# Delta-rule layers: beta folded into the keys, v projected into the carried part's bank, inversion lanes in two buffers with their steps spread between VectorE's other operations

### What is the reference?

```python
def delta_rule(q, k, v, beta):
    def step(W, inp):
        qt, kt, vt, bt = inp
        wk = jnp.einsum('bhde,bhe->bhd', W, kt)
        v_new = bt * (vt - wk)
        W = W + jnp.einsum('bhd,bhe->bhde', v_new, kt)
        out = jnp.einsum('bhde,bhe->bhd', W, qt)
        return (W, out)
    W0 = jnp.zeros((bsz, H, D, D), dtype=q.dtype)
    _, outs = jax.lax.scan(step, W0, (q, k, v, beta))
    return outs

def fast_ff(x, ln_g, ln_b, slow_w, out_w):
    h = layer_norm(x, ln_g, ln_b)
    qkvb = jnp.einsum('sbi,oi->sbo', h, slow_w).reshape(slen, bsz, H, 3 * D + 1)
    q, k, v, beta = jnp.split(qkvb, [D, 2 * D, 3 * D], axis=-1)
    q = jax.nn.softmax(q, axis=-1)
    k = jax.nn.softmax(k, axis=-1)
    beta = jax.nn.sigmoid(beta)
    attn = delta_rule(q, k, v, beta)
    o = jnp.einsum('sbd,od->sbo', attn.reshape(slen, bsz, H * D), out_w)
    return x + o
```

### What was edited?

1. Beta is no longer multiplied into v. The keys times beta (kb, and kb turned) are used wherever the left factor of A, of the scores and of the state was a plain key, so u_new is divided by beta. The right-hand side is then v itself, less the carried part.
2. v is projected two stages later, just before it is used, straight into the banks of the solve (0 and 1). For chunk 1 the carried part is accumulated into the same bank by four matmuls over both heads of a pair against a block-diagonal state, and ScalarE copies the sum out. The turned keys are stored negated, so that subtractions become additions. VectorE's two products with beta and its subtraction of the carried part are gone, as are v_rows, k_first and the copy xs of the input.
3. The state is kept block-diagonal, written by two copies of ScalarE. The state's part of chunk 1's outputs takes four matmuls in place of eight.
4. lane_a, lane_x and lane_p have two buffers, a_t and some key and query buffers have three. The blocks of A are loaded into the lanes before the inverses are written out.
5. The 62 half steps of the inversion start at the head of the stage and are put singly between other operations of VectorE; TensorE's and ScalarE's lists are reordered (scores of chunk 0 and the products of A earlier).

```diff
-        lane_a = sb("lane_a", [2 * LANES_OF, BLOCK, BLOCK])
-        lane_x = sb("lane_x", [2 * LANES_OF, BLOCK // 2, BLOCK])
+        lane_a = [sb(f"lane_a{n}", [2 * LANES_OF, BLOCK, BLOCK]) for n in range(2)]
+        lane_x = [sb(f"lane_x{n}", [2 * LANES_OF, BLOCK // 2, BLOCK]) for n in range(2)]
...
-                pool.wait_ge(s["proj_v"], c + 2)
-                pool.tensor_copy(xs[:, :], k.xn[:, cols((b + 1) % B, L)]).then_inc(s["copied"], 1)
...
-                pool.wait_ge(s["x_out"], x_left)
-                pool.tensor_copy(lane_x[:, :, :].rearrange("p c i -> p (c i)"), unit).then_inc(s["unit"], 1)
+                pool.wait_ge(s["x_out"], max(b - 1, 0) * 32)
+                pool.tensor_copy(lane_x[par][:, :, :].rearrange("p c i -> p (c i)"), unit).then_inc(s["unit"], 1)
...
+                def project_v(u):
+
+                    if not substitutes:
+                        return
+                    if u == 0:
+                        pe.wait_ge(s["second"], outputs_before)
+                    else:
+                        pe.wait_ge(s["rest"], upto[0])
+                    mm = pe.matmul(bank[0:C, PROJ_V[u], :], chunk_of(b - 2, u), w[:, 2 * NH * D:3 * NH * D],
+                                   start=True, stop=u == 0, skip_group_check=u == 1)
+                    if u == 0:
+                        mm.then_inc(s["proj_v"], 1)
...
-                    pe.wait_ge(s["state"], batches)
+                    pe.wait_ge(s["state"], 2 * batches)
                     for p in range(NP):
-                        for r in range(2):
-                            mm = pe.matmul(bank[:, (SOLVE, REST)[r], p * D:(p + 1) * D], kb_t[par][1][half(r), p, :],
-                                           state[half(r), p, :], start=True, stop=True)
+                        mm = pe.matmul(bank[0:C, PROJ_V[1], p * 128:(p + 1) * 128], k_t_last[(b - 2) % 3][:, p, 0:C],
+                                       state[:, p, :, :], start=False, stop=p == NP - 1, skip_group_check=True)
                     mm.then_inc(s["carried_sum"], 1)
...
                     for p in range(NP):
-                        for r in range(2):
-                            pe.matmul(dst(p, r), state[half(r), p, :], q_t[par][1][half(r), p, :],
-                                      start=p == 0, stop=False, skip_group_check=True)
+                        pe.matmul(bank[:, OUT, p * 128:(p + 1) * 128], state[:, p, :, :], q_t_last[(b - 2) % 3][:, p, :],
+                                  start=p == 0, stop=False, skip_group_check=True)
...
                 def copy_v(u):
-                    if prepares:
-                        act.wait_ge(s["proj_v"], c + u + 1)
-                        act.wait_ge(s["rhs"], max(c + u - 1, 0))
-                        act.activation(v_rows[u][:, :, :], heads(bank[0:C, PROJ_V[u], :]), ACT.Copy)\
-                            .then_inc(s["v"], 1)
+                    if substitutes:
+                        if u == 0:
+                            act.wait_ge(s["proj_v"], batches)
+                        else:
+                            act.wait_ge(s["carried_sum"], batches)
+                        act.activation(rhs[u][0:C], heads(bank[0:C, PROJ_V[u], :]), ACT.Copy).then_inc(s["rhs"], 1)
...
-                def right_hand_side(u):
-                    if prepares:
-                        dve.wait_ge(s["v"], c + u + 1)
-                        if substitutes:
-                            dve.wait_ge(s["second_sum"], upto[u])
-                        dve.tensor_tensor(rhs[par][u][0:C], v_rows[u][:, :, :], wide(beta[:, u]), ALU.mult)\
-                            .then_inc(s["rhs"], 1)
...
                 maximum("k", 0)
+                go_on(0, 1)
                 shift("k", 0)
+                go_on(1, 2)
                 maximum("k", 1)
+                go_on(2, 3)
                 shift("k", 1)
+                go_on(3, 4)
...
-                go_on(0, 6)
+                go_on(9, 15)
                 sums("q", 0)
+                go_on(15, 16)
                 inverse_sums("q", 0)
-                go_on(6, 10)
+                go_on(16, 24)
                 rest(0)
-                go_on(10, 12)
+                go_on(24, 28)
                 sums("q", 1)
+                go_on(28, 29)
                 inverse_sums("q", 1)
-                go_on(12, 14)
-                if substitutes:
-                    v = rhs[par][1][:, :, :].rearrange("p (n r) d -> p r n d", r=2)
-                    dve.wait_ge(s["carried_sum"], batches)
-                    dve.tensor_tensor(v, v, bank[:, 0:2, 0:NP * D].rearrange("p r (n d) -> p r n d", n=NP),
-                                      ALU.subtract).then_inc(s["carried"], 1)
-                go_on(14, 20)
+                go_on(29, 46)
                 rest(1)
-                go_on(20, BLOCK - 1)
-                right_hand_side(0)
-                right_hand_side(1)
-                mask_qk(0)
-                mask_qk(1)
+                go_on(46, 57)
+                mask_qk(0, 0)
+                go_on(57, 58)
+                mask_qk(0, 1)
+                go_on(58, 2 * BLOCK - 2)
+                mask_qk(1, 0)
+                mask_qk(1, 1)
```

More of the change, by code:

```diff
@@ L1556, in fast_weights @@
         u_new = per("u_new", [128, NH, D])
-        state = sb("state", [128, NP, D])
+        state = sb("state", [128, NP, 2, D])
         out_t = sb("out_t", [128, NP, L])
@@ L1585, in fast_weights @@
             "first_sum", "first", "rest_sum", "rest", "second_sum", "second",
-            "state_sum", "state", "carried_sum", "carried", "out_sum", "out_t", "projected", "added")}
+            "state_sum", "state", "carried_sum", "out_sum", "out_t", "projected", "added")}
         product = [sem(f"product{j}") for j in range(BLOCK - 1)]
@@ L1614, in stage @@
                         sp.dma_start(a_dram[g].rearrange("n j i -> j n i"),
-                                     a_t[par][rows_of(g), :, :, :, rows_of(g)].rearrange("j u r p i -> j (u r p) i"))\
+                                     a_t[b % 3][rows_of(g), :, :, :, rows_of(g)].rearrange("j u r p i -> j (u r p) i"))\
                             .then_inc(s["a_out"], 16)
+                if prepares:
+                    sp.wait_ge(s["a_out"], a_written)
+                    if b > 1:
+                        sp.wait_ge(inverted[-1], b - 1)
+                    for f in range(2):
+                        sp.dma_start(lane_a[par][lanes_of(f)], a_dram.rearrange("g n j i -> (g n) j i"))\
+                            .then_inc(s["a_in"], 16)
                 if inverts:
@@ L1623, in stage @@
                         sp.dma_start(x_dram.rearrange("g n (c f) i -> f (g n) c i", f=2)[f],
-                                     lane_x[lanes_of(f)]).then_inc(s["x_out"], 16)
-                if prepares:
[L1626 to L1629, removed]
+                                     lane_x[1 - par][lanes_of(f)]).then_inc(s["x_out"], 16)
                 if inverts:
@@ L1648, in _ @@
             for u in chunks:
-                for t in (k_rows[u], k_first[u], q_rows[u], kb[u], rhs[0][u], rhs[1][u]):
+                for t in (k_rows[u], q_rows[u], rhs[u]):
                     pool.memset(t[:, :, :], 0.0)
+            for t in (*kb_first, kb_last):
+                pool.memset(t[:, :, :], 0.0)
+            pool.memset(state[:, :, :, :], 0.0)
             pool.memset(x_t[:, :, :, :, :], 0.0).then_inc(cleared, 1)
@@ L1811, in join_rest @@
                         mm = pe.matmul(bank[half(1), REST, h * D:(h + 1) * D],
-                                       a_t[par][half(0), u, h % 2, h // 2, half(1)], u_new[u][half(0), h, :],
+                                       a_t[(b - 2) % 3][half(0), u, h % 2, h // 2, half(1)], u_new[u][half(0), h, :],
                                        start=True, stop=True, tile_position=(0, 64))
@@ L1949, in turned @@
                         act.wait_ge(s["turn_" + name], c + u + 1)
[L1950 to L1954, removed]
+                        act.activation(dst[:, :, :], pairs(bank[:, bk, :]), ACT.Copy,
+                                       scale=-1.0 if name == "k" else 1.0).then_inc(s[name + "_t"], 1)
                 def copy_a(u):
@@ L2018, in stage @@
                 solved(0, 1)
+                copy_a(1)
                 if substitutes:
                     act.wait_ge(s["state_sum"], batches)
-                    act.activation(state[:, :, :], bank[:, SOLVE, 0:NP * D].rearrange("p (n d) -> p n d", n=NP),
-                                   ACT.Copy).then_inc(s["state"], 1)
+                    for r in range(2):
+                        act.activation(state[half(r), :, r, :],
+                                       bank[half(r), SOLVE, 0:NP * D].rearrange("p (n d) -> p n d", n=NP), ACT.Copy)\
+                            .then_inc(s["state"], 1)
                 outputs(0)
-                turned("kb", 1, TURN_KB[1], kb_t[par][1])
-                if prepares:
-                    act.wait_ge(s["rows_k"], c + 1)
```

(32 more changed lines are left out.)

136 lines of the change are left out of this document (61 added, 75 removed).

### What does the profiler show before the change?

How to read it: one execution, slowest core, us unless ns; L and a number is a source line. 1 busy time by engine, 2 the same in 40 slices (tenths; PEclk the granted TensorE clock), 3 DMA queues, 4 the chain that set the end, 5 groups by cost and what they waited for, 6 DMA issues and landing times. The chain is left out here.

```text
span 2973.4 us, 44154 instructions
## 1 busy us (share of the span) xinstructions
PE 2360.1 (79%) x16426; PEld 1359.4 (46%) x16426; DVE 2060.1 (69%) x4491; ACT 1218.4 (41%) x1981; POOL 664.3 (22%) x648
## 2 busy tenths in 40 slices
PE   6748778787669999977888888777688888876598
PEld 2333222222233444434666666643466666665343
DVE  2256888888946777748888898712788888872332
ACT  3555555555532222253444444234344444432332
POOL 0005666667700000021111111101211121110000
PEclk9878998989879999988999999778899999986699
DMA  1000000000010000002222222210122222221000
GB/s 35 0 10 1 0 1 0 0 1 0 0 43 0 0 1 0 0 27 38 44 43 43 44 45 43 40 26 0 33 44 44 44 44 44 44 44 28 0 0 28
DMA packets 280819, 65.90 MB, mean 22 GB/s; under 512 B 272968, under 2 KB 274464, under 8 KB 280224
## 3 DMA queue, kind: packets, MB, share of 16 engines
q1 hardware_dynamic: 280608, 63.09, 11.4%
HBM read 44.20 MB, written 18.86 MB: 21 GB/s over the span
## 5 line engine op out<-in xcount | busy, mean ns | idle before, releaser
L949 POOL TENSOR_TENSOR ma_hc<-ma_state,ma_c 128x508 f32<-128x508 f32 x256 | 298.5, 1182 | 244.2 <-DVE ma_state L1048 144.5
L2143 DVE TENSOR_TENSOR fw_lane_x<-fw_lane_x,fw_lane_p 128x126 f32<-128x126 f32 (+22 forms) x992 | 300.9, 303 | 34.0
L1709 PE MATMUL fw_p<-fw_w,fw_xs 128*127 128x512 f32 (+1 forms) x512 | 226.0, 574 | 89.6 <-DVE fw_qk L2114 62.0
L2139 DVE TENSOR_TENSOR fw_lane_p<-fw_lane_a,fw_lane_x 128x126 f32<-128x126 f32 (+22 forms) x992 | 265.7, 268 | 29.6
L838 PE MATMUL ma_ps_y<-ma_hc,const 128*128 128x508 f32 x480 | 261.4, 672 | 16.3 <-POOL ma_hc L949 6.2
L1048 DVE TENSOR_TENSOR_SCAN ma_state<-ma_da,ma_ps_dbx 128x510 f32<-128x510 f32 x176 | 214.1, 1217 | 81.7 <-ACT ma_da L921 51.8
L1148 ACT ACTIVATE ex_sig<-ex_gate,ex_gate_scaled 128x508 f32<-128x508 f32 x128 | 87.5, 683 | 271.8 <-PE ex_gate L1118 271.7
L838 PEld LDWEIGHTS ma_ps_y<-ma_hc,const 128*128 128x128 f32 x480 | 97.8, 214 | 154.3 <-issue 112.1
L1709 PEld LDWEIGHTS fw_p<-fw_w,fw_xs 128*127 128x127 f32 x512 | 85.8, 203 | 157.0 <-issue 147.2
L1650 POOL MEMSET fw_k_rows<- 128x512 f32 x4 | 2.1, 524 | 659.9 <-POOLq L81 659.9
L1162 DVE SCALAR_TENSOR_TENSOR ex_gelu<-ex_gate,ex_bias,ex_sig 128x508 f32<-128x508 f32 x128 | 95.6, 747 | 64.0 <-ACT ex_sig L1148 64.0
(11 more groups left out here) (310 smaller groups left out, 5134.0 us busy)
## 6 DMA issues: line engine op xcount, KB each, us to landing
fw_lane_a<-fw_a_dram SPq DMA_DIRECT2D x64, 256.0 KB, 4.1
fw_a_dram<-fw_a_t SPq DMA_DIRECT2D x128, 64.0 KB, 2.1
fw_x_dram<-fw_lane_x SPq DMA_DIRECT2D x64, 128.0 KB, 3.0
fw_x_rows<-fw_x_dram SPq DMA_DIRECT2D x128, 64.0 KB, 3.2
fw_x_t<-fw_x_dram SPq DMA_DIRECT2D x128, 64.0 KB, 2.6
x_in<-in_x SPq DMA_DIRECT2D x4, 512.0 KB
ex_gate_up<-in_gate_up SPq DMA_DIRECT2D x1, 2048.0 KB
out<-h SPq DMA_DIRECT2D x1, 2032.0 KB, 6.2
```

The source lines that it names most:

```text
L949: pool.tensor_tensor(two(hc[m % 8][:, :]), state[m % 4][:, :, 1:L + 1], two(c_kept[n % 2][:, :]), ALU.mult).then_inc(s["hc"], 1)
L1709: pe.matmul(bank[0:C, bk, u * NH:u * NH + n] if name == "beta" else bank[0:C, bk, 0:n], xs[:, u * C:(u + 1) * C], w[:, at:at + n], start=T ...
L2139: dve.tensor_tensor(p, lane_a[:, j:j + 1, j + 1:BLOCK].to_broadcast(shape), lane_x[:, 0:shape[1], j:j + 1].to_broadcast(shape), ALU.mult)\
L2143: dve.tensor_tensor(below, below, p, ALU.subtract).then_inc(inverted[j], 1)
```

### How fast was the old version?

| what | before |
| --- | --- |
| time, median of 3 runs (lowest, highest) | 2976.84 us (2971.58, 2979.06) |
| span of the profiled execution | 2973.4 us |
| TensorE (PE) matmul busy, whole span | 2360.1 us, 79% |
| VectorE (DVE) busy, whole span | 2060.1 us, 69% |
| ScalarE (ACT) busy, whole span | 1218.4 us, 41% |
| GpSimd (POOL) busy, whole span | 664.3 us, 22% |
| in the window 1600 to 1700 us (first delta layer): PE, DVE, ACT, POOL busy | 85.86, 87.92, 42.51, 21.59 us of 100 |
| granted TensorE clock in that window | 0.91 of full speed |

### What was expected?

VectorE's in-order list was taken to carry the stage, TensorE close behind. 2.85 us off 28 full stages (37.15 to 34.3 us) is 80 us, plus some 5 us from partial ones: 2892 us, 8 times in 10 between 2850 and 2940.

### Did it help?

Run time went down by 3.6%.

The changed kernel takes 2869.69 us (median of 4 runs, 2867.19 to 2870.84) against 2977.95 us of before on the same chip (4 runs, 2971.58 to 2986.1): ratio 0.9637, 95% interval 0.9617 to 0.9657, so 108 us or 3.6 per cent less. That lies in the predicted range, 22 us under the predicted time.

The account below looks back on a forecast made before the run.

Parts of the forecast that it names:

- The two products with beta and the subtraction go, 1.9 us: VectorE's list in a delta-rule stage: products of v with beta (1.3 us) and the carried part's subtraction (0.6 us net) go.
- With them goes the waiting for the carried part, 1.6 us: VectorE's wait ahead of the subtraction, 0.85 to 2.45 us, goes too; it enters the sum as 1.6 us a stage.
- Nine places where a single step hides 0.1 us on either side: 1 us: VectorE: single inversion steps between dependent operations hide about 0.1 us latency on either side; nine places counted as 1 us.
- More steps beside GpSimd's products, 1.6 us: VectorE's inversion steps: two more meet GpSimd's products, one such addition having taken 1.07 instead of 0.26 us; costs 1.6 us.
- TensorE's carry and state outputs take half the time with half the passes, 1.1 us: TensorE: carried part and state outputs, 1.1 us each in 16 passes, take about half with 8 wider ones; 1.1 us goes.
- TensorE's 32.5 us keep the stage at 34: TensorE's work is then about 32.5 us a stage; with its remaining waits the stage can't fall far under 34 us.
- The sum: VectorE's saving in a full stage: 1.9 + 1.6 + 1.0 - 1.6 = 2.9 us.
- The partial stages and what lies around them: Outside the 28 full stages: some 5 us gained from partial ones; the drain gets the state's second copy in return.
- Slower, by four or more steps beside GpSimd's products and lane blocks that land late: Early steps meet GpSimd and wait at the stage's head: 3.5 us lost against 2.9 gained, 2995 us; slower: 0.05.

### Why was the prediction right, and which of its steps were wrong?

The prediction was 2892 us for a measured 2869.69 (before: 2977.95), from 3.0 us less in each full stage where it had said 2.85. The main cause is that VectorE, which works through one list in order, had 4.1 us less to do in a stage of 37.4 us: occupied for 35.46 us before and 31.32 after. Given back three operations of the same size at their old places, with the lanes' buffers and steps as they had been, the kernel took 2964.7 us and its full stages 37.42 us; without the three it took 2919.2. Taken back in this order, those operations make 1.5 of the gain of 3.6 per cent, the spread half steps 1.1 (2901.8 us with the steps at their old places), the second buffers of the lanes 0.6 (2919.2 with neither), and everything else 0.4.

- "The two products with beta and the subtraction go, 1.9 us": right. Three such operations took 1.91 us of the list when they were given back. One of them also stood in TensorE's chain, and no run tells how much of its price lies there.
- "With them goes the waiting for the carried part, 1.6 us": wrong as a gain. That wait, 1.70 us a stage, did vanish, but waits moved: VectorE now waits for 1.60 us for the rest and 1.31 us for the inverses' rows. In all it waits 1.0 us longer than before. The step took a wait's length for what its removal is worth, without asking which wait comes next on an engine that another one feeds.
- "Nine places where a single step hides 0.1 us on either side: 1 us": too small. With the steps at their old places VectorE was occupied for 33.93 us, with them spread 31.32: 2.6 us. The steps gained 1.5 us (19.9 to 18.4), and the operations between them 1.1: the reciprocals of the keys' sums went from 0.57 to 0.18 us, sums and maxima from 5.6 to 4.9 us.
- "More steps beside GpSimd's products, 1.6 us": far too much. The half steps of a stage took 2.1 us more than their shapes need before (above all 1.07 against 0.26 us, 1.08 against 0.29, and 0.60 against 0.19 for the first product) and 2.4 us more after (0.78 against 0.24, 1.02 against 0.28, 1.01 and 0.58 against 0.29), so 0.3 us was added. The half steps at the head of the stage run while GpSimd is idle. An addition of two operands in SBUF took 1.02 us beside one of GpSimd's products and 0.27 us alone, while a shift that reads PSUM took its usual 0.68 us. The Trainium skill, "GPSIMD Engine Reference", in its table of specifications, says that GpSimd shares its SBUF interfaces with VectorE and contends with instructions that have two SBUF inputs; the trace agrees.
- "TensorE's carry and state outputs take half the time with half the passes, 1.1 us": wrong. 8 passes took 1.12 and 1.16 us, 16 had taken 1.11 and 1.09. A pass over 128 rows started every 111 ns, and so did a pair of passes over 64 rows each, whose two members started 7 ns apart. The Trainium skill, "TensorEngine Tiling (Array Packing)", under Key Properties, says that different tiles of the array can load weights and multiply in parallel; these starts agree. The block-diagonal state therefore bought no time on TensorE.
- "TensorE's 32.5 us keep the stage at 34": the number was met, for another reason. The 32.5 us don't come out of the rows given, where 85.86 us of 100 are 31.9 us a stage and 1.1 us less are 30.8; measured, TensorE was busy for 31.2 us a stage before and 31.5 us after. What closes the stage is a loop: 5.9 us of VectorE from the rest of chunk 1 to the last inversion step, 7.2 us for the inverses over DRAM, 3.5 us of VectorE up to the corner blocks and 17.5 us of TensorE from there back to the rest of chunk 1, 34.0 us in all. 1.3 us of added operations on VectorE outside this loop left the time at 2857.0 us and 0.9 us of added matmuls outside it at 2863.6 us; 1.2 us of operations on VectorE inside it cost 44 us, of which some 31 us are their own length and the rest goes with a lower granted clock.
- The clock has no term in the prediction. Stages of the changed kernel took 32.8 us at a granted clock of 1.00 and 34.1 us at 0.90, with TensorE's stretch of the loop 16.3 and 17.5 us long. In the full stages the clock was 0.94 before and 0.90 to 0.91 after. At the full clock alone the gain is 3.5 us a stage (36.3 to 32.8), where 3.0 us was measured in the mean. That this mean comes so near the predicted 2.85 us is luck in this respect too.
- The sum was right by errors that cancelled: 1.9 + 1.6 + 1.0 - 1.6 = 2.9 us was predicted; 1.9 us of operations and 2.2 us net of spreading, less 1.0 us of added waiting, were measured, 3.1 us in the first of the two layers. The partial stages and what lies around them were sized too small. Twenty-six full stages gave 79 us and the rest 29; two full stages lie in that rest, worth some 6 us, so about 23 us stands against the prediction's 5. The last three stages of the two layers alone gave 16 us, 10 of them by the spread half steps; what shortened the others was not followed further.
- Slower, by four or more steps beside GpSimd's products and lane blocks that land late: not seen. The blocks were loaded 8 us before the inverses were written, and VectorE never waited for them in a full stage from 1400 to 1800 us.

### What carries over to other kernels?

A removed wait is worth what the next wait leaves of it, so add up an in-order engine's occupied time from start to start, and ask for the waits again; two engines that both wait at different places point to a loop, and one operation added inside and one outside it show where the next microsecond has to come from. Compare stages at the same granted clock before a small difference is put down to an edit: 0.90 in place of 1.00 was worth 1.3 us of a stage here, more than most of the terms above. Single independent operations put between dependent ones gain on both sides (2.6 us of VectorE's list here, 1.7 us of the stage at the full clock), most where the operations are short. Two small matmuls on separate halves of the array can together take as long as one over all of it (a pair or a single one every 111 ns), so folding them into a block-diagonal one can save passes and no time.

### What did the runs show of the hardware that was not expected?

- Matmuls over 64 rows that alternate between the halves of the array start in pairs 7 ns apart, a pair every 109 to 111 ns (16 in 1.09 and 1.11 us); those over 128 rows with 128 columns start every 111 ns (8 in 1.12 us). All of these ran at the full granted clock.
- At half of the granted clock 64 matmuls of 32x32 took 1.92 us in place of 1.20, and a stage of the changed kernel with a mean clock of 0.90 took 34.1 us in place of 32.8. The same list of work ran at different mean clocks from stage to stage, from 0.86 to 1.00.
- An addition of two SBUF operands was held to the end of GpSimd's product: started at 1728.18 us beside one that ran from 1728.03 to 1729.07, it ended at 1729.20, 1.02 us in place of 0.28.
- A dependent operation after one over 127x512 elements starts 0.71 us behind it, an independent one 0.60 us; with a small step in between, the pair of gaps is still 0.71 us (1714.95, 1715.54 and 1715.66 us in VectorE's timeline of the changed kernel), so the step costs nothing.
- Added work made the kernel no slower in two of three places, and in one of them it became 13 us faster, together with a granted clock of 0.892 to 0.898 in place of 0.888. These runs don't show what raised it.
